# First-layer masks added by four 64 by 64 products; output and feed-forward weights in one buffer

### What does this kernel compute?

```python
def _L0_xattn_ref(q, k, v, w_q, w_k, w_v, w_out, mask):
    # query, key, value: projections of q, k, v, split into 8 groups of 4 heads of 16
    scores = jnp.einsum('bghnd,bgsd->bghns', query, key) / D_HEAD ** 0.5
    scores = jnp.where(mask, scores, jnp.finfo(scores.dtype).min)
    attention = jax.nn.softmax(scores, axis=-1)
    out = jnp.einsum('bghns,bgsd->bghnd', attention, value)
    return out.transpose(0, 3, 1, 2, 4).reshape(b, n, D_MODEL) @ w_out.T

x = x + jnp.tanh(g_xattn[0]) * _L0_xattn_ref(_layernorm(x), ctx_4096, ctx_4096, ..., mask_SxS2_bk0)
x = x + jnp.tanh(g_ffn[0]) * _L0_ffn_ref(_layernorm(x), ...)   # base_out = x @ kernel + bias, plus LoRA
```

### What does the change do?

For tiles of 128 positions that are not seeded, the two mask products of 128 by 128 (one per bank) become four of 64 by 64, made after both score products: rows 0 to 63 of the identity and of the masks write the first bank, rows 64 to 127 the second, and in each bank one product writes output partitions 0 to 63, the other 64 to 127. For the two that cross halves, mX holds a copy of the masks with the two halves exchanged, made by two DMAs. Tiles of 65 positions keep their product. Wd and WoX become one buffer; its contents are loaded anew for each batch, WoX after the previous F, Wd after Y. The costs in the plan stay as they were.

```diff
--- before.py
+++ after.py
@@ -206,17 +206,18 @@
                 put(34 + 2 * i, ("EA", i))
             for i in range(B):
                 put(37 + 2 * i, ("EB", i))
-            put(46, ("rest",))
+            put(46, ("rest",), ("wo_in", 0))
         else:
             put(8, ("Y", b - 1, 0))
             put(12, ("Y", b - 1, 1))
-            put(13, ("var", b - 1, 1), ("root", b - 1, 1))
+            put(13, ("var", b - 1, 1), ("root", b - 1, 1), ("wd_in", b - 1))
             put(14, ("xn", b - 1, 1))
             put(18, ("TX", b - 1, 1, 0))
             put(20, ("TX", b - 1, 1, 1))
             put(24, ("AX", b - 1))
             put(28, ("F", b - 1, 0))
             put(32, ("F", b - 1, 1))
+            put(34, ("wo_in", b))
         if b + 1 < B:
             put(34, ("var", b + 1, 0), ("root", b + 1, 0))
             put(36, ("xn", b + 1, 0))
@@ -299,6 +300,7 @@
         o.dense(2)
         o.item(("Y", b, 0))
         o.item(("Y", b, 1))
+        o.other(("wd_in", b))
         o.other(("var", b, 1))
         o.other(("root", b, 1))
         o.dense(2)
@@ -621,7 +623,7 @@
         halves = sb("halves", [P, 2], F32, mA)
         eye32 = sb("eye32", [P, RANK], F32, mA)
         WoX = sb("WoX", [P, G0 // 2, D], F32, mA)
-        Wd = sb("Wd", [P, KC, D], F32, mA)
+        Wd = WoX
         gcol = sb("gcol", [P, TILES * 4], F32, mA)
         AE = sb("AE", [P, KC, B, 3 * RANK], F32, mA)
         BE = sb("BE", [3 * RANK + 1, B, D], F32, mA)
@@ -632,6 +634,7 @@
         mT8 = bytes8[:, QT * N0:QT * N0 + len(KT0) * Q].rearrange("p (t q) -> p t q", q=Q)
         mq = sb("mq", [P, QT, N0], BF16, mA)
         mT = sb("mT", [P, len(KT0), Q], BF16, mA)
+        mX = sb("mX", [P, len(KT0), Q], BF16, mA)
         junk = sb("junk", [P, 3, 402], BF16, mA)
         VX = sb("VX", [P, len(KT0), G0, 2 * D0], F32, mA)
         NMT = sb("NMT", [ROWS, 2, P], BF16, mA)
@@ -714,6 +717,7 @@
         loaded_eff = sem("loaded_eff")
         loaded_rest = sem("loaded_rest")
         masks_made = sem("masks_made")
+        masks_crossed = sem("masks_crossed")
         tanh_done = sem("tanh_done")
         loaded_ctx = [sem(f"loaded_ctx_{c}") for c in range(NC0)]
         ctx_loaded = sem("ctx_loaded")
@@ -740,6 +744,8 @@
         odd_ready = sem("odd_ready")
         on_ready = sem("on_ready")
         gate_made = sem("gate_made")
+        loaded_wo = sem("loaded_wo")
+        loaded_wd = sem("loaded_wd")
 
         x_done = sem("x_done")
         ring1_ready = sem("ring1_ready")
@@ -974,6 +980,12 @@
                         for r, part in enumerate(PART_Q):
                             sp.dma_start(QX[D0 * r:D0 * r + D0, g, :], QS[D0 * g:D0 * g + D0, part, :]
                                          ).then_inc(stacked[g], 16)
+                elif kind == "masks":
+                    sp.wait_ge(masks_made, 2)
+                    half = P // 2
+                    for r in range(2):
+                        at, of = slice(r * half, (r + 1) * half), slice((1 - r) * half, (2 - r) * half)
+                        sp.dma_start(mX[at, 0:N0 // P, :], mT[of, 0:N0 // P, :]).then_inc(masks_crossed, 16)
                 elif kind == "mrow":
                     G = step[1]
                     sp.wait_ge(freed[bank(("M", G))], used(("M", G)))
@@ -993,13 +1005,19 @@
                                      ).then_inc(loaded_rest, 16)
                         sp.dma_start(BE[2 * RANK:3 * RANK, b, :], sharedB).then_inc(loaded_rest, 16)
                         sp.dma_start(BE[3 * RANK:3 * RANK + 1, b, :], bias).then_inc(loaded_rest, 16)
+                elif kind == "wo_in":
+                    b = step[1]
+                    if b:
+                        sp.wait_ge(ring_ready, made["F", b - 1, QT - 1])
                     for j in range(J):
                         for r in range(2):
                             row = (2 * j + r) * D0
                             sp.dma_start(WoX[row:row + D0, :, :],
                                          wo0.rearrange("(k r j d) n -> j r d k n", r=2, j=J, d=D0)[j, r]
-                                         ).then_inc(loaded_rest, 16)
-                    sp.dma_start(Wd[:], dense.rearrange("(c p) n -> p c n", p=P)).then_inc(loaded_rest, 16)
+                                         ).then_inc(loaded_wo, 16)
+                elif kind == "wd_in":
+                    sp.wait_ge(ring_ready, made["Y", step[1], QT - 1])
+                    sp.dma_start(Wd[:], dense.rearrange("(c p) n -> p c n", p=P)).then_inc(loaded_wd, 16)
 
             sp.wait_ge(x_done, XB)
             for step in plan1:
@@ -1293,7 +1311,8 @@
                 elif kind == "Y":
                     b, qt = step[1:]
                     if first:
-                        te.wait_ge(loaded_rest, 16 * (3 * B + 2 * J + 1))
+                        te.wait_ge(loaded_rest, 16 * 3 * B)
+                        te.wait_ge(loaded_wo, 16 * 2 * J * (b + 1))
                         te.wait_ge(on_ready, G0 * (b + 1))
                     mm = te.matmul(o, ON[:, i, qt * P:(qt + 1) * P], WoX[:, i, :], start=first, stop=last)
                 elif kind == "AX":
@@ -1309,6 +1328,8 @@
                 elif kind == "F":
                     b, qt = step[1:]
                     rows = slice(qt * P, (qt + 1) * P)
+                    if first:
+                        te.wait_ge(loaded_wd, 16 * (b + 1))
                     if not last:
                         te.matmul(o, XNT[:, i, rows], Wd[:, i, :], start=first, stop=False)
                         continue
@@ -1351,15 +1372,24 @@
                         if t == 0:
                             te.wait_ge(m_rows, 32 * (G + 1))
                     o = PS[0:w, 2 + 2 * (m % 2) + h, :]
-                    if m in seeds:
-                        if h == 0:
-                            te.wait_ge(seed_done, seeds[m] + 1)
-                        mm = te.matmul(o, KX[:, g, s:s + w], QX[:, g, h * BANK:(h + 1) * BANK], start=False,
-                                       stop=True, skip_group_check=True)
-                    else:
-                        te.matmul(o, KX[:, g, s:s + w], QX[:, g, h * BANK:(h + 1) * BANK], start=True, stop=False)
-                        mm = te.matmul(o, identb[0:w, 0:w],
-                                       mT[0:w, t, :].unsqueeze(1).to_broadcast([w, 2, Q]), start=False, stop=True)
+                    crossed = w == P and m not in seeds
+                    if m in seeds and h == 0:
+                        te.wait_ge(seed_done, seeds[m] + 1)
+                    mm = te.matmul(o, KX[:, g, s:s + w], QX[:, g, h * BANK:(h + 1) * BANK], start=m not in seeds,
+                                   stop=m in seeds, skip_group_check=m in seeds)
+                    if crossed and h == 1:
+                        if m == 0:
+                            te.wait_ge(masks_crossed, 32)
+                        half = P // 2
+                        for r in range(2):
+                            at = slice(r * half, (r + 1) * half)
+                            for c in range(2):
+                                by = (mT if r == c else mX)[at, t, :].unsqueeze(1).to_broadcast([half, 2, Q])
+                                mm = te.matmul(PS[c * half:(c + 1) * half, 2 + 2 * (m % 2) + r, :], identb[at, at], by,
+                                               start=False, stop=True)
+                    elif m not in seeds and w < P:
+                        mm = te.matmul(o, identb[0:w, 0:w], mT[0:w, t, :].unsqueeze(1).to_broadcast([w, 2, Q]),
+                                       start=False, stop=True)
                     if h == 1:
                         mm.then_inc(st_ready, 1)
                 elif kind == "PV":
```

### What did one profiled run look like?

The page is one execution under the profiler, slowest core; times in us unless marked ns, Lnnn a source line. Parts: engine busy times, 40 slices in busy tenths (PEclk is TensorE's granted clock), DMA queues, the critical chain, the costliest instruction groups (busy, mean ns, idle before and its releaser), DMA issues.

```text
span 2458.7 us, 36616 instructions
## 1 busy us (share of the span) xinstructions
PE 2359.2 (96%) x13312; PEld 1510.4 (61%) x13312; DVE 1570.6 (64%) x3617; ACT 1298.3 (53%) x1636; POOL 160.5 (7%) x158
## 2 busy tenths in 40 slices
PE   7889999899999999999999999999999999999998
PEld 4234443344334533338999777777777777777775
DVE  6555576667666776843454666666676776666664
ACT  1455456555565565662323555555565645555553
POOL 3000000000000023400000000000000000000000
PEclk8889999999999999999999999999999999999998
DMA  5221130004000124504776423333332322233211
GB/s 171 42 81 32 26 96 1 1 11 102 9 1 4 39 63 144 193 1 165 245 246 222 132 66 92 92 92 92 101 91 68 88 63 80 81 92 92 75 26 35
DMA packets 135445, 206.36 MB, mean 84 GB/s; under 512 B 68694, under 2 KB 109150, under 8 KB 131426
## 3 DMA queue, kind: packets, MB, share of 16 engines
q1 hardware_dynamic: 133682, 194.19, 27.5%
q0 software_dynamic: 1584, 9.84, 1.2%
HBM read 133.56 MB, written 54.03 MB: 76 GB/s over the span
## 4 chain that ended last, share of the span: by engine, by line
PE 73%; DVE 4%; ACT 2%; issue 2%; DMA 1%; SPq 0%; DVEq 0%; ACTq 0%
PE PS L1229 9%; PE PS L1376 6%; PE PS L1443 5%; PE PS L1288 5%; PE PS L1494 4%; PE PS L1495 4%; PE PS L1496 4%; PE PS L1524 4%; PE PS L1515 4%; PE PS L1516 4%; PE PS L1360 4%; PE PS L1361 3%; PE PS L1451 1%; PE PS L1459 1%; PE PS L1461 1%
## 5 line engine op out<-in xcount | busy, mean ns | idle before, releaser
L1749 DVE CUSTOM_DVE_ANT_0 junk<-PS,mq 128x400 bf16<-128x400 f32 (+1 forms) x1024 | 558.2, 573 | 246.0 <-PE PS L1288 239.7
L1608 ACT ACTIVATE PT<-PS 128x1024 f32<-128x1024 f32 (+1 forms) x416 | 425.2, 1024 | 369.2 <-PE PS L1361 300.7
L1648 ACT ACTIVATE PT<-PS 128x512 f32<-128x512 f32 (+1 forms) x480 | 285.4, 597 | 388.6 <-PE PS L1496 380.6
L1844 DVE TENSOR_REDUCE pm<-PS 128x1 f32<-128x466 f32 x512 | 316.4, 637 | 69.4 <-PE PS L1443 65.1
L1288 PE MATMUL PS<-KX,QX 96*128 96x400 bf16 (+1 forms) x1024 | 334.1, 346 | 14.3 <-DVE RC L1773 8.6
L1869 DVE TENSOR_TENSOR PL<-PT,PH 128x1024 fp32r<-128x1024 f32 (+1 forms) x240 | 293.5, 1223 | 61.1 <-ACT PH L1656 60.8
L1376 PE MATMUL PS<-PT,VX 128*32 128x256 f32 (+1 forms) x3328 | 272.7, 400 | 18.3 <-ACT OS L1624 11.1
L1656 ACT CAST PH<-PT 128x1024 fp32r<-128x1024 f32 (+1 forms) x240 | 251.9, 1049 | 7.7
L1360 PE MATMUL PS<-QX,KX 98*128 98x512 bf16 (+1 forms) x600 | 235.3, 392 | 15.3 <-DMA QX<-NMT 15.3
L1288 PEld LDWEIGHTS PS<-KX,QX 96*128 96x128 bf16 x1024 | 94.6, 98 | 230.6 <-issue 118.3
L1361 PE MATMUL PS<-mT,identb 128*128 128x512 bf16 (+1 forms) x600 | 234.4, 391 | 0.0
(11 more groups left out here) (201 smaller groups left out, 3686.1 us busy)
## 6 DMA issues: line engine op xcount, KB each, us to landing
VD<-KO SPq DMA_DIRECT2D x48, 384.0 KB, 3.1
KD<-KO SPq DMA_DIRECT2D x36, 384.0 KB, 2.7
WqH<-WQD SPq DMA_DIRECT2D x16, 768.0 KB, 4.3
WqL<-WQD SPq DMA_DIRECT2D x16, 768.0 KB, 5.9
WoH<-WOD SPq DMA_DIRECT2D x16, 768.0 KB, 5.4
WoL<-WOD SPq DMA_DIRECT2D x16, 768.0 KB, 8.0
KX<-KS SPq DMA_DIRECT2D x192, 50.0 KB, 2.2
C<-in_ctxT POOLq DMA_DIRECT2D x3, 3202.0 KB, 14.5
```

The costliest lines, as they stand in the source:

```text
L1608: ae.activation(PT[0:w, m % 2, :], PS[0:w, 2 + 2 * (m % 2):4 + 2 * (m % 2), :].rearrange("p a n -> p (a n)"), ACT.Exp, scale=D0 ** -0.5).t ...
L1749: ve.tensor_tensor_reduce(junk[:, bank_of[step], 0:w], PS[:, bank(step), 0:w], mq[:, row % QT, s:s + w], 1.0, MASKED, ALU.add, ALU.max, pm ...
L1844: ve.tensor_reduce(pm[:, row, c:c + 1], PS[:, bank1(step), 0:CH1[c][1]], AX.X, ALU.max).then_inc(freed1[bank1(step)], 1)
```

### What were the times without the change?

| What | Value |
|---|---|
| Time, median of 3 runs | 2480.72 us (2473.38 to 2484.31) |
| Profiled execution: its time / its span | 2460.51 us / 2458.7 us |
| Mean granted TensorE clock | 0.972 |
| TensorE busy / VectorE / ScalarE | 2359.2 us (96%) / 1570.6 us (64%) / 1298.3 us (53%) |
| Chain that ended last, TensorE's share | 73% |

### Faster or slower?

Change in run time: +0.91%.

The changed kernel takes 2494.83 us (median of 15 runs, 2489.68 to 2505.89); beside it the kernel before took 2473.38 us (15 runs). The ratio is 1.0091, with an interval of 1.0071 to 1.0111: 21 us slower. The profiled execution took 2491.74 us.

A forecast was written before the change was run, and what follows sets the result against it. TensorE was taken to bound the stretch where the change acts; 275 tiles x (0.23 x 0.1 - 0.77 x 0.02) gave about 2 us gained, with copies and reloads at nothing: 2478 us, range 2445 to 2515.

The forecast's parts named there:

- TensorE bounds the first layer: From 400 to 700 us TensorE is busy 287.91 of 300 us, so time it gains or loses there should reach the end.
- Four small products overlap fully, and entering and leaving their shape eats the gain: Per unseeded full tile: 0.21 us streaming plus 0.24 us switching, against 0.43 us before; 0.02 us lost where a full product follows.
- Where the value product follows directly, 0.1 us is gained, in a fifth to a quarter of the tiles: In unseeded full tiles with the value product next, one shape switch was paid before; about 0.1 us gained, share 0.23.
- the loss of 0.02 us in every other tile: In the 0.77 of about 275 tiles where a full product follows, the mask costs 0.45 us against 0.43.
- the sum was made at one clock: Over about 275 tiles, gains of 0.1 us and losses of 0.02 us were summed without a clock term: about 2 us gained.
- at nothing, within 3 us: The mask copy and the two weights reloaded each batch are issued many tiles ahead of use: no cost, within 3 us.
- The rival named for the slower side: In the mask products, row groups don't overlap: 0.21 us more per tile, about 2537 us; no chance of its own given.

### Why was the prediction wrong?

The kernel was forecast 2 us faster at 2478 us, most likely within 0.5% of before. Measured: 21 us slower, 2494.83 us, inside the range of 2445 to 2515 us but on the other side of no change; a slowdown of over 0.5% had a chance of 0.30. The main cause is the granted clock, which the small mask products lowered and which the forecast left out. A weight reload that the forecast had put at nothing is the second.

- **TensorE bounds the first layer: right.** With one mask product fewer per tile and no other change the kernel became 49 us faster (2471.6 to 2422.2 us), of the 278 x 0.21 = 58 us that it streams less.
- **Four small products overlap fully, and entering and leaving their shape eats the gain: right, within 0.02 us.** Forecast were 0.45 us for a tile's mask against 0.43 before; the trace has 0.43 to 0.44, so these tiles neither gain nor lose. The page "TensorEngine Tiling (Array Packing)" of the Trainium skill says under "Tiling Modes" that a change of tiling mode drains the engine; the trace agrees, with 0.09 us on the way in and 0.13 on the way out. With four products of 128 by 64, which stream as much as the two before, the mask costs 0.55 + 0.09 = 0.64 us per tile, and the kernel took 52 us more.
- **Where the value product follows directly, 0.1 us is gained, in a fifth to a quarter of the tiles: right.** There a full mask product held TensorE 0.31 us before the change, 0.34 us pass for all four now, and with the 0.09 us in front a tile's mask costs 0.43 us instead of 0.53. That is the case of 66 of the 278 tiles, 24%, which gives an estimate of 66 x 0.1 = 6.6 us. At half clock, where a full product takes 0.43 us, the four also save: 0.57 - 0.43 + 0.57 = 0.71 us instead of 0.86. With the four small products alone put into the kernel before, mean time x mean granted clock (the run in microseconds of full clock) fell by 8.6 us, against the 2 us of the forecast; the term that was too large was the loss of 0.02 us in every other tile. How much of the 8.6 us each of the two gains was, was not measured apart.
- **The step that failed: the sum was made at one clock.** It priced every product at its full-clock length and had no term for the granted clock. With the four small products alone put into the kernel before (both weight buffers kept, 2484.52 us against 2472.46), the mean clock fell from 0.970 to 0.962. At its 2389.4 us of full clock that is 2389.4 / 0.9617 - 2389.4 / 0.9699 = 21 us, which turned a gain of 9 us into a loss of 12. This is the main cause. In the whole changed kernel the mean clock was 0.958, which by the same sum is worth 30 us, against 6 us of shorter work; part of those 30 belongs to the late wait told below. That kernel has no long wait in the first layer that the kernel before has not (from 20 us on the longest is 3.3 us in both); after one of them (3.03 us, against 2.92 before) its profiled run went on at 1.2 GHz for over 20 us, and that of the kernel before for 3.4. Most of the drop came only with both parts of the change together: with the same changes of shape but four products of 128 by 64, which stream twice as long, the clock was 0.971, with one full product left out and no change of shape 0.9675, with both, in three different splits of the array, 0.961 to 0.962. The Trainium skill, on the page "TensorE: Matmul & The Clock Gate", under "A second HAM failure mode: psum-queue depth-cycling", tells of a kernel that cycles through PSUM banks and whose small idle times between groups of matmuls make the clock swing. The runs agree with it only in part: the kernel with the four products of 128 by 64 has such idle times, 0.09 and 0.13 us per tile, and kept its clock.
- **The second step that failed: the reloads "at nothing, within 3 us".** It was right that both weights arrive before their own use: TensorE never waits for them. What it missed is who stands behind them. In the last batch the reload of the feed-forward weights waits for Y in the one in-order DMA queue, the staging of the second layer's weights behind it slips by 12 us, and the row maxima of a group behind that: TensorE waits 10.5 us, some 8 of them and 9 us behind them at the half clock. With the reload of the feed-forward weights put behind the first store of the staging, and that of the output weights behind its last loads, the wait was 2.2 us and the kernel 12 us faster, 2482.85 us. The shared buffer with its reloads alone, with the mask products as before, cost 4.6 us, with an interval from 0 to 0.48%; its profiled run had a wait of 11.4 us, but was the slowest of its 12. The two halves alone (12 + 5 us) don't quite add up to 21, which the intervals allow.
- **The rival named for the slower side, that the row groups don't overlap (58 us), did not occur.** All four start within 0.01 us.

What stays open is why a stretch at half clock lasts as long as it does. That the mask products lower the clock is shown by the mean clocks of 12 runs with them and 29 without, whose ranges (0.956 to 0.965 and 0.965 to 0.974) touch only at one value. That they do it by lengthening these stretches rests on single profiled runs: their lengths vary from wait to wait, and the kernel before has long ones too.

### What carries over to other kernels?

A product packed into tiles of the array pays for the change of shape on both sides; unless what it saves in streaming is well above that (here 0.21 against 0.22 us), nothing is gained. Here only the tiles whose small products stood next to other packed work gained at full clock, 0.1 us each. Where the engine has waits after which its clock falls, compare time x clock and the clock apart, between kernels with the same waits: a change can shorten the work and still lengthen the run. A load moved into an in-order queue is priced by what stands behind it, and not by when its own data are needed.

### What did the runs show of the hardware?

Four products of 64 by 64 in two row and two column groups, into two banks, start within 0.01 us and overlap: the next full product starts 0.34 us after them, as after two overlapped ones of 128 by 64 or 64 by 128 (0.32 to 0.34 us). A single full product is followed after 0.22 us.

After a wait of 3.03 us TensorE was busy for 19.86 of 20 us, all at 1.2 GHz. Across kernels of one plan the mean clock was 0.961 to 0.962 with half of the mask streaming and the changes of shape, whichever way the array was split, 0.9675 without the changes of shape, and 0.9706 with them and all of the streaming, against 0.970 to 0.971 of the kernel before. Between runs of one kernel the time follows the clock: of the kernel before, one run at 0.973 took 2457.22 us, and one at 0.965 took 2482.59 us.
